# Edge network of a GNN: SyncE fetches one tile of node rows in 64 with register addresses, GpSimd gathers the rest

## The edit

In 22 groups (23, 31, 39 and so on to 191) the eighth tile is not gathered by GpSimd. SyncE fetches its 128 rows one by one: in each of the eight groups of a round it loads 16 row numbers into registers and issues 16 transfers of one row (384 bytes) each, into one of two places `HAND`, which lie in the memory of `PARTS`, unused in this stage. Early in the kernel, the row numbers are copied to DRAM in transposed order, and right before the edge network they are loaded as one line into one partition. TensorE waits for 128 transfers on a semaphore of the place and takes the tile from `HAND`. SyncE's loop covers two rounds of eight groups instead of one, and so does TensorE's.

```diff
+HANDED = 22
+HANDS = 1
...
+        hand_rows = nc.dram_tensor("hand_rows", (HANDS * HANDED, P), I32, kind="Internal").ap()
...
+        HAND = [[PARTS[:, (2 * h + k) * 2 * D:(2 * h + k + 1) * 2 * D].bitcast(F32) for k in range(2)] for h in range(HANDS)]
+        HROW = PARTS[0:1, 8 * D:8 * D + 2 * HANDS * HANDED * P].bitcast(I32)
...
+        def hand_over(eng, etype, h, o, k, part, rows):
+
+            first = h * HANDED * P + part * rows
+            _, values = nc.values_load_multi_w_load_instructions(
+                HROW[0:1, bass.ds(o * P + first, rows)], engines=[etype], min_val=0, max_val=P * NT - 1,
+                skip_runtime_bounds_check_because=NONE)
+            for r in range(rows):
+                p = part * rows + r
+                eng.dma_start(HAND[h][k][p:p + 1, :], table_rows[0][bass.ds(values[r], 1), :]).then_inc(e_hand[h][k], 16)
...
+            sp.wait_ge(s_src, 6)
+            for h in range(HANDS):
+                handed = SRC[:, 2 * TPG * TPG:(2 + HANDED) * TPG * TPG].rearrange("p (o c) -> p o c", c=TPG * TPG)
+                sp.dma_start(hand_rows[h * HANDED:(h + 1) * HANDED, :].rearrange("o p -> p o"),
+                             handed[:, :, TPG * TPG - 1 - h], allow_slow_non_contiguous=True).then_inc(e_hrow, 16)
...
-                def eight(o):
+                def eight(o, handed=None, place=None):
+                    if handed is not None:
+                        sp.wait_ge(e_pre, handed * 16 + 16)
                     for k in range(8):
                         g = o * 8 + (k + 4)
                         destinations(g + 2, (g + 2) * GE, k)
                         table_window(g + 2, (k + 2) % 4)
                         edge_loads(g, g * GE, k)
+                        if handed is not None:
+                            hand_over(sp, ET.SP, 0, handed, place, k, P // 8)
...
-                with sp.Fori(1, GROUPS // 8 - 1) as o:
-                    eight(o)
-                    if units:
-                        out_rows(o - 1)
-                        turned_rows(o)
+                with sp.Fori(0, HANDED // 2) as i:
+                    for n in range(2):
+                        eight(i * 2 + (n + 1), i * 2 + n, n)
+                        if units:
+                            out_rows(i * 2 + n)
+                            turned_rows(i * 2 + (n + 1))
...
+            sp.wait_ge(e_hrow, 16 * HANDS)
+            sp.dma_start(HROW, hand_rows.rearrange("(a o) p -> a (o p)", a=1)).then_inc(e_hrow, 16)
+            sp.wait_ge(e_hrow, 16 * HANDS + 16)
             with sp.If(fast > 0):
                 edge_network(True)
...
-                    for n in range(tiles_of(g, GROUPS)):
+                    handed = HANDS if g >= 2 * 8 and g % 8 == 7 else 0
+                    for n in range(tiles_of(g, GROUPS) - handed):
                         gather_tile(6, g % PLACE, g * TPG + n, n, e_rows[g % PLACE])
...
-            def first_layer(k, q, done, tiles_in=TPG):
+            def first_layer(k, q, done, tiles_in=TPG, handed=None):
+
+                def rows_at(i):
+                    h = TPG - 1 - i
+                    return G[:, q, i, 0:D] if handed is None or h >= HANDS else HAND[h][handed]
...
-                        last = pe.matmul(PS[0:D, bank, i * P:(i + 1) * P], G[:, q, 4 * b + i, 0:D], ident[:, :],
+                        last = pe.matmul(PS[0:D, bank, i * P:(i + 1) * P], rows_at(4 * b + i), ident[:, :],
                                          start=False, stop=(i == n - 1))
...
-                    pe.wait_ge(e_rows[k % 4], quad * (16 * TPG) + ((k // 4 + 1) * 16 * TPG - short))
-                    first_layer(k % 2, k % 4, e_pre, tiles_of(g))
+                    if rows is None:
+                        rows = quad * (16 * TPG) + ((k // 4 + 1) * 16 * TPG - short)
+                    pe.wait_ge(e_rows[k % 4], rows)
+                    if handed is not None:
+                        for h in range(HANDS):
+                            pe.wait_ge(e_hand[h][handed], visit * (16 * P) + 16 * P)
+                    first_layer(k % 2, k % 4, e_pre, tiles_of(g), handed)
...
-                with pe.Fori(1, GROUPS // 8) as o:
-                    eight(o, units)
+                eight(1, units)
+                with pe.Fori(0, HANDED // 2) as i:
+                    for n in range(2):
+                        eight(i * 2 + (n + 2), units, n, i)
```

More of the change, by code:

```diff
@@ L336, in build @@
         e_rows = [sem(f"e_rows{k}") for k in range(PLACE)]
+        e_hand = [[sem(f"e_hand{h}{k}") for k in range(2)] for h in range(HANDS)]
+        e_hrow = sem("e_hrow")
         f_oh, f_sum, f_acc = (sem(n) for n in ("f_oh", "f_sum", "f_acc"))
@@ L2463, in edge_network, with hidden_layer @@
             def edge_network(units):
-                def hidden_layer(g, k, quad):
+                def hidden_layer(g, k, quad, rows=None, handed=None, visit=None):
                     pe.wait_ge(e_oht, g + 1)
@@ L2478, in rest, with eight @@
                     message_sums(k % 2, g * 2, e_msg, e_sum, tiles_of(g))
-                def eight(o, unit=False):
+                def eight(o, unit=False, handed=None, visit=None):
                     for k in range(8):
-                        hidden_layer(o * 8 + (k + 1), k % 4 + 1, o * 2 + k // 4)
+                        if k % 4 == 2 and handed is not None:
+                            now = k == 6
+                            whole, missing = 2 * handed + 5 + now, handed + now
+                            rows = visit * (16 * (4 * TPG - 2 * HANDS)) + 16 * (whole * TPG - missing * HANDS)
+                            hidden_layer(o * 8 + (k + 1), k % 4 + 1, o * 2 + k // 4, rows, *((handed, visit) if now else ()))
+                        else:
+                            hidden_layer(o * 8 + (k + 1), k % 4 + 1, o * 2 + k // 4)
                         rest(o * 8 + k, k)
@@ L2496, in edge_network @@
                     if k < 3:
-                        hidden_layer(g + 1, k + 1, GROUPS // 4 - 1)
+                        rows = 16 * (GROUPS // 4 * TPG - HANDED * HANDS) - SHORT if k == 2 else None
+                        hidden_layer(g + 1, k + 1, GROUPS // 4 - 1, rows)
                     rest(g, k)
```

## The program it belongs to

```python
h = jnp.maximum(_layernorm(x, axis=-1), 0.0)
# _L3_gnn_ref:
e = jnp.concatenate([h[src], h[dst]], axis=-1)
e = jax.nn.relu(e @ Wm1 + bm1) @ Wm2 + bm2
e = e * drop_mask                       # edge_attr_96
m = jax.ops.segment_sum(e, dst, num_segments=n)
z = jnp.concatenate([h, m], axis=-1)
h_new = jax.nn.relu(z @ Wu1 + bu1) @ Wu2 + bu2
x = x + h_new
```

## Where the time went without the edit

| | before |
|---|---|
| median of 3 runs | 9699.68 us (9673.62 to 9707.38) |
| the profiled execution, its own time | 9707.32 us |
| its span | 9705.5 us |
| PE busy | 7822.4 us (81%) |
| POOL (GpSimd) busy | 5467.5 us (56%) |
| DVE busy | 3536.0 us (36%) |
| ACT busy | 1560.7 us (16%) |
| gathers at L769 in the whole kernel | 2238, 2226.0 us busy, 995 ns each |

### One profiled run, no edit

The page is one execution under the profiler, slowest core; times in us unless marked ns, Lnnn a source line. Parts: engine busy times, 40 slices in busy tenths (PEclk is TensorE's granted clock), DMA queues, the critical chain, the costliest instruction groups (busy, mean ns, idle before and its releaser), DMA issues. The chain is left out here.

```text
span 9705.5 us, 145714 instructions
## 1 busy us (share of the span) xinstructions
PE 7822.4 (81%) x53653; PEld 5900.4 (61%) x53653; DVE 3536.0 (36%) x7247; ACT 1560.7 (16%) x3141; POOL 5467.5 (56%) x5654
## 2 busy tenths in 40 slices
PE   2888888788887888788887888788886777777777
PEld 1666566566665666566665666566665666666666
DVE  7667666233331222222221222222223333333333
ACT  3656555000010000000000000000000111111111
POOL 2455544465545666466655666455554666666665
PEclk9999999899998999899998999999997888888888
DMA  5222222444444444544454444544443444444443
GB/s 105 90 87 95 86 90 90 148 146 140 145 155 145 149 151 152 163 145 140 146 162 138 143 143 143 162 143 144 148 144 113 118 124 118 124 119 123 118 124 106
DMA packets 556320, 1267.89 MB, mean 131 GB/s; under 512 B 262360, under 2 KB 314523, under 8 KB 548843
## 3 DMA queue, kind: packets, MB, share of 16 engines
q1 hardware_dynamic: 280328, 788.83, 24.9%
q0 software_dynamic: 180736, 361.95, 15.4%
q10 hardware_dynamic: 94948, 113.19, 3.4%
HBM read 1074.75 MB, written 196.02 MB: 131 GB/s over the span
## 5 line engine op out<-in xcount | busy, mean ns | idle before, releaser
L2331 PE MATMUL PS<-PARTS,work 128*128 128x288 bf16 x27440 | 3899.1, 298 | 600.0 <-issue 506.0
L2331 PEld LDWEIGHTS PS<-PARTS,work 128*128 128x128 fp8e4 x27440 | 2759.1, 102 | 1569.6 <-issue 830.4
L769 POOL DMA_INDIRECT GF<-table,SRC x2238 | 2226.0, 995 | 1588.5 <-issue 601.3
L780 POOL DMA_INDIRECT work<-newparts,SRC x1695 | 1612.2, 951 | 1341.6 <-PE PS L2312 484.4
L780 POOL DMA_INDIRECT GF<-newparts,SRC x1680 | 1600.1, 952 | 1055.2 <-issue 452.7
L2452 PE MATMUL PS<-PARTS,work 128*128 128x289 bf16 x5488 | 1014.6, 297 | 0.0
L2278 PE MATMUL PS<-work 128*96 128x128 f32 x3126 | 618.7, 380 | 467.6 <-issue 242.2
L1111 ACT ACTIVATE work<-PS 128x396 fp8e4<-128x396 f32 x1792 | 838.1, 501 | 643.7 <-PE PS L2388 485.3
L2278 PEld LDWEIGHTS PS<-work 128*96 128x96 f32 x3126 | 564.8, 244 | 505.2 <-issue 504.9
L2388 PE MATMUL PS<-FREE 128*128 128x396 bf16 x1792 | 619.3, 347 | 290.0 <-ACT work L1111 143.9
L1754 DVE TENSOR_TENSOR work<-PS,REL 128x1024 bf16<-128x1024 f32 (+1 forms) x621 | 753.4, 1214 | 0.4 <-issue 0.3
(11 more groups left out here) (278 smaller groups left out, 6169.6 us busy)
## 6 DMA issues: line engine op xcount, KB each, us to landing
work<-amat SPq DMA_DIRECT2D x280, 896.0 KB
work<-amat SPq DMA_DIRECT2D x280, 672.0 KB
work<-in_dst_dram SPq DMA_DIRECT2D x195, 512.0 KB
amat<-work SPq DMA_DIRECT2D x56, 1568.0 KB
work<-in_edge_attr_dram SPq DMA_DIRECT2D x195, 384.0 KB
GF<-table,SRC POOLq DMA_INDIRECT x2238
PARTS<-newparts SPq DMA_DIRECT2D x35, 1008.0 KB, 7.5
work<-newparts,SRC POOLq DMA_INDIRECT x1695
```

The lines of the kernel that those rows point to most:

```text
L769: pool.indirect_dma_start(G[:, k, i, 0:D], None, table_rows[a % 2], bass.IndirectOffsetOnAxis(ap=SRC[:, tile:tile + 1], axis=0)).then_inc( ...
L780: pool.indirect_dma_start(GP[place_of(g)][:, i, :], None, part_rows[a % 2], bass.IndirectOffsetOnAxis(ap=SRC[:, tile:tile + 1], axis=0)).t ...
L2331: last = pe.matmul(PS[:, DENSE_B[b], 0:PQ], AB[m][:, jj * WIN:(jj + 1) * WIN].bitcast(FP8), PARTS[:, j * PQ:j * PQ + PQ], start=(j == 0), ...
```

## On the chip

The kernel became slower by 6.3%.

What follows compares the result with a forecast made beforehand. The prediction took GpSimd's gather bursts to pace the edge network: 27.5 us saved, 5 us added for the indices, about -22 us net, with SyncE's row transfers fitting its room. It forecast 9682 us, range 9655 to 9765.

Steps and rivals of the forecast that it cites:

- The stage is paced by GpSimd's bursts of gathers: Edge network: eight gathers of 1.25 us, then a fixed-length pause of 2.1 us; each group with one gather less saves 1.25 us.
- 27.5 us: Edge network: total saving forecast from taking one gather of 1.25 us out of 22 of the 196 groups.
- TensorE's arithmetic: Edge network rival: the pause is TensorE's own pace, so the saved gather is worth nothing, about 9705 us; no separate chance.
- 203.6 us in all: GpSimd's longer pauses after every eighth gather, over 1,200 us of the edge network; read as 2.1 us per group.
- Sixteen issues of 0.33 us are 5.3 us: SyncE's row transfers per group in the edge network fit beside its three other issues, if the register loads overlap.
- the cost of a register load at worst: SyncE: two issues with a register load between them stand 3.1 us apart at worst.
- The slower side: Edge network: SyncE's sixteen loads run serially, exceeding a period; destinations 2 us late in 176 groups, about 10050 us; slower 0.28.
- Five microseconds for the indices and their load: Transposing the indices early and loading them before SyncE's first edge-network fetches adds perhaps 5 us on the path.

## Looking back

### Why the prediction was wrong

The main cause: SyncE became the engine that paces the edge network. Its work for one group, three loads, the load of sixteen row numbers and sixteen row transfers of three instructions each, took more time than a group had taken before, 11.8 us. In 1,200 us the changed kernel did 78 groups instead of 102, that is 15.4 us a group. The 176 groups in which SyncE has rows to fetch, longer by 3.6 us each, make about 630 us; the time rose by 606 us (from 9701.78 to 10307.35 us, ratio 1.0627 [1.0608, 1.0645]). Without the row transfers, their register loads and TensorE's wait for them, the same kernel was 0.4% faster than the kernel before.

- **The stage is paced by GpSimd's bursts of gathers, so a gather saved saves 1.25 us: this step held.** With the row transfers left out, a group of seven gathers took 10.28 us beside 11.73 us for one of eight, with a pause of 1.84 us beside 2.03 and 2.05 us, and the kernel was 38 us (20 to 55 us) faster than the kernel before; forecast were 27.5 us. With nearly all gathers left out, a group took 10.6 us on the mean, with SyncE as the limit: TensorE's arithmetic is not what made 11.8 us. Two slips of the prediction decide nothing: it read GpSimd's pauses between bursts from 8200 to 9400 us as 203.6 us in all, while 13.2 us more are put down to TensorE, and its 9682 us lies 18 us below the median of 9699.68 us before, not the 22 us of its sum.
- **Sixteen issues of 0.33 us are 5.3 us, for which SyncE has room: this step failed.** The 0.33 us were those of a transfer's own instruction, not of all that SyncE runs for it. First, a row with a register address is three instructions: without gathers beside them, 29, 228 and 37 ns at the median, and sixteen rows take 6.47 us, 0.40 us each. That alone would have fitted: with GpSimd's gathers taken out, SyncE needed 10.0 to 10.6 us for a group. Second, and decisive, while GpSimd gathers, each of SyncE's instructions can take about 0.7 us, even register instructions, which went from at most 43 ns to 757 ns. A block of sixteen rows then took 6.8 to 13.1 us, 11.0 us at the median. GpSimd gathers for 9.7 us of 11.8 us, so this is the usual state and not the exception.
- **The trace of the kernel before had shown it.** Between the issue of the destinations and that of the table window, with one register load and a few register instructions between them, lay 3.1 us in a burst (9020.96 to 9024.05 us); with the gathers left out the same two issues stand 1.2 us apart. The prediction took these as the cost of a register load at worst, and judged that loads would overlap. The loads were cheap: one instruction of 0.97 us brings all sixteen row numbers. What was slow were the register instructions around the load, and the change multiplies exactly these. In the kernel before, the two of the table window (min/median/max in ns, 8200 to 9400 us) were:

```profile
L628 SPq FUSED_REGOPS  x101: 3/37/727, 8205.1 to 9391.0; - x101
L628 SPq MOVE QW<-qtable x101: 2/14/709, 8205.6 to 9391.0; - x101
```

- **The slower side was named, with 10050 us, but for another reason**: sixteen loads one after the other. What should follow from them did happen, SyncE over a period and the destinations late, but by 3.6 us a group and not 2. The chance given to it, 0.28, and the upper bound of the range, 9765 us, were set as if it were the unlikely case. SyncE's room, 11.8 us a group, should have been compared with the work at the slowed pace: sixteen rows at 0.7 us, by the pieces of about that length into which a burst cuts SyncE's work, are already an estimated 11 us.
- **Five microseconds for the indices and their load were a term of the sum that no run shows**: the edge network's first message multiply came at 7395.4 us, before 7403.3 us.
- **The cost has a threshold.** Eight rows a group instead of sixteen cost 0.3% (ratio 1.0031 [1.0010, 1.0053]) instead of 6.2 to 6.3%, with SyncE just full. And sixteen transfers with addresses fixed in the program, which takes away two of three instructions and the load of the row numbers, cost nothing that can be measured (9448.83 us in a single run; before, 9423.15 to 9503.30 us on that chip). So neither the number of transfers nor the 384 bytes in each is enough; it takes a row as SyncE has to issue it with a register address, under the gathers. Whether the transfer itself is dearer with such an address was not tried apart from its two register instructions and the load.

How the slow-down passes from GpSimd to SyncE was not shown. That the gathers do it was: it goes when they go, though the DMA engines then moved as much (99 GB/s against 94) and as many instructions were loaded. Whether it is GpSimd's issuing or the transfers that it starts stays open, as both went together. In the burst from 9014.87 to 9024.55 us the slow pieces of SyncE ran from 9017.00 to 9026.34 us, about 2 us later at either end.

The Trainium skill, "Perfetto Trace Analysis", section "What 'DMA-bound' means", lists as one limit the engine that issues, whose track is then solid with transfers. The trace after agrees in part: SyncE's issues and register loads are 49.0% of the edge network's chain and SyncE hardly pauses, but 35.9% of the chain is time for which the profile shows nothing that was waited for. The Trainium skill, "DMA: Bandwidth & Descriptors", section "Issuing engines are not separate DMA queues", calls the issuing time usually small beside the transfer. How long one row's transfer takes, no run here shows; but issued one after the other, sixteen rows of 384 bytes with register addresses took SyncE 6.5 us without gathers and up to 13.1 us beside them, and this set the pace.

### What to carry to other kernels

Before work is moved to an engine that seems idle, count its instructions per period, address arithmetic included, and price them at the pace they have while the busy engines are busy, not at the best row of the trace. SyncE, which only issues transfers, has no busy time in this profile; its room has to be read from its longer pauses between instructions, here 659 us of 1,000 before and 18 us after. A throughput limit has a threshold: here half of the moved work cost 0.3% and all of it 6%.

### What the runs showed of the hardware

- While GpSimd issued indirect gathers, register instructions of SyncE that take 29 and 37 ns took up to 757 ns; with the gathers gone, at most 37 and 43 ns. In the burst shown, the slow pieces began and ended about 2 us after the burst.
- In the kernel before and in the one without row transfers, ScalarE, VectorE and GpSimd start within 0.2 us of each other after a burst of eight gathers, GpSimd 1.9 to 2.2 us behind its end in the bursts read here; after one of seven GpSimd started 1.84 us behind it, and the three within 0.5 us. The period followed the burst (10.28 and 11.73 us). That the bursts also hold up the signals of the other engines would fit, but was not tried by itself.
